# Graph layer with linear attention on one core: the key product by 64x64 pairs, one exponential, and edge indices made early

**Trace summary.** One profiled execution on the slowest core, in us unless ns is written; L12 is line 12 of the kernel. 1 busy time (PEld: TensorE's weight loads), 2 busy tenths in 40 slices (PEclk: granted clock), 3 DMA queues, 4 the chain that ended last, 5 costly groups with the idle time before them and its releaser, 6 DMA issues.

```text
span 2748.8 us, 49206 instructions
## 1 busy us (share of the span) xinstructions
PE 2621.1 (95%) x18350; PEld 1585.4 (58%) x18350; DVE 2291.4 (83%) x5243; ACT 1273.0 (46%) x1821; POOL 382.5 (14%) x595
## 2 busy tenths in 40 slices
PE   5799999869999999999999999999999999999996
PEld 4788888734555555555555555555555555555554
DVE  6678888758888888888888888888888888888884
ACT  1688888644343434434343443434343443434341
POOL 2124433100110101011010101011010101001010
PEclk9899999979999999999999999999999999999998
DMA  9985555536656565666656565665656566665642
GB/s 296 364 290 157 154 153 153 155 73 142 134 135 146 123 154 123 150 127 146 139 130 152 119 152 128 149 130 139 141 129 154 122 148 131 145 138 132 149 95 44
DMA packets 736703, 408.19 MB, mean 149 GB/s; under 512 B 678702, under 2 KB 678702, under 8 KB 736376
## 3 DMA queue, kind: packets, MB, share of 16 engines
q1 hardware_dynamic: 720072, 342.59, 53.3%
q10 hardware_dynamic: 10672, 41.94, 3.8%
q0 software_dynamic: 5760, 20.97, 3.4%
HBM read 146.38 MB, written 93.39 MB: 87 GB/s over the span
## 4 chain that ended last, share of the span: by engine, by line
PE 82%; DVE 8%; DMA 3%; issue 3%; ACT 2%; POOL 1%; DVEq 0%; ACTq 0%; SPq 0%; POOLq 0%
PE ps L950 20%; PE ps L953 19%; PE ps L952 19%; PE ps L959 4%; PE ps L960 4%; PE ps L961 4%; DMA agg_rows<-xn,e_idx 2%; PE ps L979 2%; PE ps L871 2%; DVE stats L1117 1%; PE ps L1005 1%; PE ps L887 1%; DVE mreg L1177 1%; PE ps L989 1%; PE ps L991 1%
## 5 line engine op out<-in xcount | busy, mean ns | idle before, releaser
L950 PE MATMUL ps<-w_hi,zreg 128*128 128x512 f16 x1264 | 482.5, 382 | 1.2 <-DMA zreg<-greg 1.2
L952 PE MATMUL ps<-w_lo,zreg 128*128 128x512 f16 x1264 | 480.6, 380 | 0.0
L953 PE MATMUL ps<-w_hi,zreg 128*128 128x512 f16 x1264 | 480.6, 380 | 0.0
L952 PE MATMUL ps<-mreg,zreg 128*128 128x512 f16 x1264 | 479.1, 379 | 0.0
L953 PE MATMUL ps<-mreg,zreg 128*128 128x512 f16 x1264 | 479.1, 379 | 0.0
L950 PE MATMUL ps<-mreg,zreg 128*128 128x512 f16 x1264 | 479.0, 379 | 0.0
L753 ACT ACTIVATE greg<-greg,sc 128x1024 f16<-128x1024 f32 x79 | 90.7, 1148 | 435.5 <-DVE greg L1405 435.5
L594 POOL TENSOR_TENSOR phi<-phi,z 128x1024 f32<-128x1024 f32 x79 | 151.3, 1915 | 854.0 <-DVE z L1394 854.0
L724 ACT ACTIVATE xn<-zreg,mv 128x1024 f32<-128x1024 f32 x79 | 98.0, 1241 | 331.4 <-POOL mv L590 331.4
L762 ACT ACTIVATE exb<-exb 128x73 f32<-128x73 f32 x79 | 21.0, 266 | 478.1 <-DVE exb L1322 478.1
L950 PEld LDWEIGHTS ps<-w_hi,zreg 128*128 128x128 f16 x1264 | 123.6, 98 | 157.3 <-issue 21.7
(11 more groups left out here) (267 smaller groups left out, 5529.0 us busy)
## 6 DMA issues: line engine op xcount, KB each, us to landing
xreg<-in_x_dram SPq DMA_DIRECT2D x156, 512.0 KB, 4.2
greg<-agg_rows SPq DMA_DIRECT2D x78, 512.0 KB, 5.1
out_dram<-zreg SPq DMA_DIRECT2D x78, 512.0 KB, 3.5
agg_rows<-zreg ACTq DMA_DIRECT2D x10, 2048.0 KB, 15.0
agg_rows<-zreg ACTq DMA_DIRECT2D x16, 1024.0 KB, 5.4
zreg<-in_L_gnn_W_dram SPq DMA_DIRECT2D x1, 4096.0 KB, 14.0
agg_rows<-zreg ACTq DMA_DIRECT2D x1, 4096.0 KB, 13.9
zreg<-in_L_mix_Wo_dram SPq DMA_DIRECT2D x2, 1536.0 KB, 9.6
```

The source lines that it names most:

```text
L950: pe.matmul(bank(4 + h), lhs[:, c, :], u_hi[:, c, cols], start=(quarter == 0 and c == 0), stop=False)
L952: pe.matmul(bank(4 + h), lhs[:, c, :], u_lo[:, c, cols], start=False, stop=False)
L953: mm = pe.matmul(bank(4 + h), lhs[:, C + c, :], u_hi[:, c, cols], start=False, stop=(quarter == 3 and c == C - 1))
```

**Old kernel.**

| what | value |
|---|---|
| time, median of 3 runs (lowest to highest) | 2752.17 us (2751.41 to 2753.34) |
| profiled execution: its time, its span | 2751.19 us, 2748.8 us |
| busy share of the span: TensorE, VectorE, ScalarE, GpSimd | 95%, 83%, 46%, 14% |
| pass 1 in the span | about 105 to 510 us |
| tiles of pass 1 between 200 and 500 us | 53, so 5.66 us a tile |
| tiles 1 to 13, without edges | about 4.45 us a tile |
| VectorE operations in the edge steps that form the index | 0.15 to 0.35 us each, 1.66 us together for three tiles |
| ScalarE in pass 1: pass for the negative part of k, exponential, each for one half | 0.58 us, 0.63 us |
| TensorE, edge products | about 1.95 us for three tiles |

**Task.**

```python
xn = layernorm(x)                       # rows
# graph part: h = xn @ W.T + b; out[src] += norm * h[dst], with self loops
# attention part, per head, over all 10000 rows:
k = einsum('bhsd,hde->bhse', xn, Wk)
v = einsum('bhsd,hde->bhse', xn, Wv)
phi_k = elu(k) + 1.0
kv = einsum('bhsd,bhse->bhde', phi_k, v)
k_sum = phi_k.sum(axis=2)
# phi_q = elu(q) + 1; ctx = phi_q @ kv / (phi_q . k_sum + eps); mix = ctx @ Wo
x = x + graph(xn) + mix
x = x + ffn(layernorm(x))               # a gated feed-forward with 8 experts, top 2
```

**Modification.** The product for k of a tile is made per head, as 64x64 products on the upper and the lower half of the rows, into one bank for each half; a product of ones adds 1 to every element first, so the bank holds k+1. ScalarE takes one exponential of the bank with bias -1 where it took a negated relu and an exponential, and VectorE forms max(min(exp(k), 1), k+1) where it formed max(k, 0) + exp(min(k, 0)). The transposed tile gets two buffers and the normalised one four; TensorE transposes the next tile ahead of the key-value product, and statistics run three tiles ahead. The target index of each edge is made for four edge tiles at a time in tiles 1 to 5, where each edge tile made its own; the scatter of the sums is issued one step earlier. The loops of pass 1 are written out.

```diff
--- before.py
+++ after.py
@@ -14,6 +14,7 @@
 RING = 3
+XSLOTS = 4
@@ -96,7 +97,7 @@
     P1_A = (NT - P1_FIRST - RING * ET - 4) // RING
-    assert P1_A >= 1 and ET % 2 == 0 and ET >= 6
+    assert P1_A >= 1
@@ -142,8 +143,9 @@
         xn1 = [mreg[:, 3 * D + s * XNW:3 * D + (s + 1) * XNW].rearrange("p (c f) -> p c f", c=C)
-               for s in range(RING)]
-        ex1 = mreg[:, 3 * D + 3 * XNW:4 * D + 3 * XNW]
+               for s in range(XSLOTS)]
+        one16 = mreg[:, 7 * D + 64:7 * D + 64 + HALF].bitcast(F16).rearrange("p (k n) -> p k n", k=2)
+        ex1 = ns[:, :, :].rearrange("p k n -> p (k n)").bitcast(F32)
@@ -173,7 +175,8 @@
         phi = sb("phi", [P, D])
-        x1T = phi[:, :].rearrange("p (c n) -> p c n", c=C)
+        x1Tb = nT[:, :, :].rearrange("p k n -> p (k n)").bitcast(F32)
+        x1T = [t[:, :].rearrange("p (c n) -> p c n", c=C) for t in (phi, x1Tb)]
@@ -194,7 +197,7 @@
         same = sb("same", [P, P])
-        same_t = sb("same_t", [P, P])
+        lower = xT[:, :, :].rearrange("p k n -> p (k n)").bitcast(F32)[:, 0:4 * P].rearrange("p (t e) -> p t e", t=4)
@@ -216,9 +219,10 @@
         mvt = sb("mvt", [P, NT, 2])
-        e_dst = sb("e_dst", [P, 1], I32)
-        e_idx = sb("e_idx", [P, 1], I32)
-        e_sc = sb("e_sc", [P, 8])
+        e_dup = sb("e_dup", [P, ET])
+        e_idx = sb("e_idx", [P, ET], I32)
+        e_sc = sb("e_sc", [P, 1])
+        neg1 = sb("neg1", [P, 1])
@@ -289,10 +293,9 @@
         kexp_done = sem("kexp_done")
-        k_neg = sem("k_neg")
...
         kv_done = sem("kv_done")
-        e_cols = sem("e_cols")
+        e_index = sem("e_index")
@@ -344,32 +347,14 @@
-
-            for t in range(P1_FIRST):
+            for t in range(P1_BEFORE):
                 step(Tile(t))
-            with eng.Fori(0, P1_A) as i:
+            for e in range(ET):
                 for u in range(RING):
-                    step(Tile(P1_FIRST + u, i))
-            first = P1_FIRST + RING * P1_A
-
-            def period(e, tile):
-                for u in range(RING):
-                    edge(e, u)
-                    step(tile + u)
-                edge(e, RING)
-
-            def at(e):
-                period(Edges(e), Tile(first + RING * e))
-
-            at(0)
-            at(1)
-            with eng.Fori(1, ET // 2 - 1) as i:
-                for k in range(2):
-                    period(Edges(k, i), Tile(first + RING * k, i * 2))
-            at(ET - 2)
-            at(ET - 1)
-            for t in range(first + RING * ET, NT):
+                    edge(Edges(e), u)
+                    step(Tile(P1_BEFORE + RING * e + u))
+                edge(Edges(e), RING)
+            for t in range(P1_LAST, NT):
@@ -387,10 +372,12 @@
         PREP_OHN = PREP_DIST + 2 * len(GROUPS) + 3
-        PREP_ALL = PREP_OHN + 4
+        PREP_ALL = PREP_OHN + 4 + XSLOTS
+        E_GROUPS = ET // 4
+        E_INDEXED = 3 * E_GROUPS + 4
...
         GATE_EXP, GATE_N = 9, 27
-        E_STATS, E_SCALED, E_N = 10, 12, 13
+        E_STATS, E_SCALED, E_N = 4, 6, 6
@@ -537,43 +524,45 @@
             rstd1(Tile(1))
+            rstd1(Tile(2))
...
             def step(t):
-                if (t + 2).within(NT):
-                    rstd1(t + 2)
+                if (t + 3).within(NT):
+                    rstd1(t + 3)
...
 
-                pool.wait_ge(e_cols, e.n + 1)
+                pool.wait_ge(idx_loaded, 32)
...
                     out=xe[e.slot], out_offset=None, in_=x,
-                    in_offset=bass.IndirectOffsetOnAxis(ap=e_dst[:, :].bitcast(U32), axis=0),
+                    in_offset=bass.IndirectOffsetOnAxis(ap=dst_i[:, e.n:e.n + 1].bitcast(U32), axis=0),
...
                 first, more = e.i is None and e.base == 0, e.i is not None or e.base + 1 < ET
-                if part == 0 and more:
-                    fetch(e + 1, 1 if first else e.n * 2)
+                if part == 0:
+                    if more:
+                        fetch(e + 1, 1 if first else e.n * 2)
+                    if not first:
+                        scatter(e.n, e.n * 2 + (1 if more else 0))
...
                     pool.tensor_tensor(e_mv[:, 1:2], e_mv[:, 1:2], mhalf[:, 0:1], ALU.pow).then_inc(e_rstd, 1)
-                    if not first:
-                        scatter(e.n, e.n * 2 + (1 if more else 0))
...
                 pool.wait_ge(e_out_act, n)
-                pool.wait_ge(e_chain, n * E_N)
+                pool.wait_ge(e_index, E_INDEXED)
...
                 pool.indirect_dma_start(
-                    out=agg, out_offset=bass.IndirectOffsetOnAxis(ap=e_idx[:, :].bitcast(U32), axis=0),
+                    out=agg, out_offset=bass.IndirectOffsetOnAxis(ap=e_idx[:, n - 1:n].bitcast(U32), axis=0),
@@ -636,41 +625,37 @@
 
-            def negative_exp(o, i, negated, done, count):
-
-                act.activation(o, i, ACT.Relu, scale=-1.0).then_inc(negated, 1)
-                act.wait_ge(negated, count)
-                act.activation(o, o, ACT.Exp, scale=-1.0).then_inc(done, 1)
...
                 act.wait_ge(rstd1_ready, count_of(t, 2, 2))
-                wait(act, kv_done, count_of(t - RING, 1, 1))
+                wait(act, kv_done, t.n - XSLOTS + 1)
                 m = mv[t.slot]
-                act.activation(xn1[t.slot][:, :, 0:P], xin[t.slot][:, :].rearrange("p (c f) -> p c f", c=C),
+                act.activation(xn1[t.n % XSLOTS][:, :, 0:P], xin[t.slot][:, :].rearrange("p (c f) -> p c f", c=C),
...
                     act.wait_ge(x1_turned, count_of(t, 2, h + 1))
-                    wait(act, k_done, count_of(t - 1, 2, h + 1))
-                    act.activation(x1T[:, h * CH:(h + 1) * CH, :].rearrange("p c n -> p (c n)"), bank(h),
+                    wait(act, k_done, count_of(t - 2, 2, 2))
+                    act.activation(x1T[t.n % 2][:, h * CH:(h + 1) * CH, :].rearrange("p c n -> p (c n)"), bank(h),
...
             normal(Tile(0))
+            normal(Tile(1))
...
                 if (t + 1).within(NT):
-                    normal(t + 1)
+                    turn(t + 1)
+                if (t + 2).within(NT):
+                    normal(t + 2)
...
                     wait(act, phik_ready, count_of(t - 1, 2, h + 1))
-                    negative_exp(ex1[:, h * HALF:(h + 1) * HALF], bank(2 + h), k_neg, kexp_done, count_of(t, 2, h + 1))
-                if (t + 1).within(NT):
-                    turn(t + 1)
+                    act.activation(ex1[:, h * HALF:(h + 1) * HALF], bank(2 + h), ACT.Exp, bias=neg1[:, 0:1])\
+                       .then_inc(kexp_done, 1)
@@ -862,14 +847,14 @@
                     for c in range(CH):
-                        mm = pe.transpose(wide(h, P, c), xn1[t.slot][:, h * CH + c, 0:P], ident[:, :])
+                        mm = pe.transpose(wide(h, P, c), xn1[t.n % XSLOTS][:, h * CH + c, 0:P], ident[:, :])
...
                     mm = pe.matmul(bank(4 + c // 3)[:, (c % 3) * (P + 1):(c % 3 + 1) * (P + 1)],
-                                   phi1[t.slot][0:rows, c * P:(c + 1) * P], xn1[t.slot][0:rows, c, :],
+                                   phi1[t.slot][0:rows, c * P:(c + 1) * P], xn1[t.n % XSLOTS][0:rows, c, :],
@@ -878,17 +863,22 @@
             def step(t):
+                if (t + 1).within(NT):
+                    turn(t + 1)
...
                     keyval(t - 2, P)
-                for h in range(2):
-                    pe.wait_ge(x1T_ready, count_of(t, 2, h + 1))
-                    wait(pe, phik_ready, count_of(t - 1, 2, h + 1))
-                    for c in range(CH):
-                        mm = pe.matmul(wide(2 + h, P, c), x1T[:, h * CH + c, :], wkbd[:, h * CH + c, :],
-                                       start=True, stop=True)
-                    mm.then_inc(k_done, 1)
-                if (t + 1).within(NT):
-                    turn(t + 1)
+                pe.wait_ge(x1T_ready, count_of(t, 2, 2))
+                wait(pe, phik_ready, count_of(t - 1, 2, 2))
+                halves = [slice(i * DH, (i + 1) * DH) for i in range(2)]
+                for i, rows in enumerate(halves):
+                    pe.matmul(bank(2 + i), one16[rows, 0, 0:P], one16[rows, 1, :], start=True, stop=False,
+                              skip_group_check=True)
+                for c in range(C):
+                    for i, rows in enumerate(halves):
+                        mm = pe.matmul(wide(2 + i, DH, c), x1T[t.n % 2][rows, c, :], wkbd[rows, c, rows],
+                                       start=False, stop=(c == C - 1), skip_group_check=True)
+                        if c == C - 1:
+                            mm.then_inc(k_done, 1)
@@ -1158,12 +1148,16 @@
             do(dve.tensor_tensor(rowsum[:, :], bank(3)[:, 0:NT], dis2[:, :], ALU.add))
-            for s in range(RING):
+            for s in range(XSLOTS):
                 do(dve.memset(xn1[s][:, :, P:P + 1], 1.0))
+            do(dve.memset(one16[:, 0, :], 1.0))
+            do(dve.memset(one16[:, 1, :], 1.0 / DH))
+            do(dve.memset(neg1[:, :], -1.0))
...
```

(54 more changed lines are left out.)

**Predicted.** The prediction took TensorE to bound the edge tiles of pass 1. Savings of 45 us there, 4 in the six tiles behind and 3 in the first 13 sum to 52 us, giving 2700 us, range 2676 to 2722.

**Outcome.** Change in run time: +0.19%.

| | kernel before | kernel after |
|---|---|---|
| time, median of 10 runs (lowest to highest) | 2752.31 us (2749.51 to 2754.77) | 2757.13 us (2753.99 to 2761.08) |
| ratio, 95% interval | | 1.0019 [1.0011, 1.0027] |
| span of the profiled execution | 2748.8 us | 2753.5 us |
| k of one tile on TensorE, ones included, start to next product | 1.79 us | 2.05 to 2.09 us |
| tile with edges, mean of 48 | 5.67 us | 5.48 us |

The account below looks back on a forecast made before the run.

Parts of the forecast that it names:

- The overlap: Pass 1, k: float32 products on both halves of the rows run together, as pass 2's pairs do at 34 ns for two.
- The ones: Pass 1, k: the added products of ones were to need 0.2 us a tile.
- the halving: Pass 1, k: 16 pairs at half of 112 ns need 0.9 us; with ones 1.1, saving 0.7 a tile.
- a tile would take 4.9 us: Pass 1, tiles with edge work: 4.9 us a tile in place of 5.66, 0.75 saved on 60 tiles, 45 us.
- forecast 4.2: Pass 1, edge tiles: VectorE holds about 4.7 us a tile and loses 0.55, so 4.2 plus its waits.
- 45 forecast: Pass 1, the 60 tiles with edge work: 0.75 us saved on each, 45 us in all.
- the first 13 tiles were to gain 3 us: Start of pass 1: little gain since DMA engines are busy 0.97 of the time; 3 us, index work included.
- the sum: Whole kernel: 45 us from edge tiles, 4 from the six behind, 3 from the first 13, 52 us saved.
- The tail: End of pass 1: the six tiles behind the edge tiles were to give 4 us.
- The way in which it would be slower: Pass 1, k: unoverlapped float32 halves at 112 ns each; k 3.8 us, tile 7.3, about 2888 us; chance of slower 0.04.

**Why the prediction was wrong.**

**The main cause: k did not get shorter.** The prediction took the 34 ns in which two float16 products of 64 columns pass in pass 2 and saw in it that the halves of the rows overlap. Then it gave a pair of float32 halves half of the 112 ns of an instruction with 128 streamed columns, since it streams 64. It came to 0.9 us for k and 0.2 us for the ones, 1.1 us in place of 1.79. The overlap was right: two halves start 3 to 4 ns apart. The ones came out as sized (0.23 us). The step that failed is the halving: a pair still took 112 ns, and k's products 1.82 to 1.86 us, 2.05 to 2.09 with the ones. With half the streamed columns a pair stayed at 112 ns; with 64 loaded tokens in place of 128 it fell to 58. So the load of 128 columns of stationary operand sets the pace of these float32 pairs; half the rows and half, or a quarter, of the streamed columns did not shorten it. The term was worth 0.7 us saved a tile; with the ones it came out as 0.3 us lost, a difference of 1.0 us on each of 79 tiles. With whole blocks of 128x128 put back and the rest of the change kept, the kernel took 1.0003 of the kernel before, where the prediction's reasoning would have it 40 to 55 us slower than the kernel after.

The Trainium skill, in "TensorE: Matmul & The Clock Gate", section "LDWEIGHTS (loading the stationary operand)", says that the time of a load goes by the columns of the stationary operand and not by its rows. The section "Weight-path perf modes — Fast Weight Load (FWL) and DoubleRow" says that the fast load is not for float32. The runs agree: at 64 rows and 128 loaded columns a float32 pair takes 112 ns and a float16 pair 34 (24 pairs in 0.81 us), and with 64 loaded columns the float32 pair takes 58. By the first section's figure a load of 128 columns is estimated at 107 ns and one of 64 at 53, near the 112 and 58 measured.

**k explains about half of the distance.** With four of the eight pairs k with the ones costs 1.16 us, about the 1.1 of the forecast, and that kernel took 2726.68 us in one execution: 24 us less than the kernel before, where 52 were forecast. Of the 28 missing, 12 are lost in the start and the first 13 tiles and 14 in the tiles with edges (some 4 of these because k was 1.16 us and not 1.1). They stay lost although k is short.

**Nearly right: a tile would take 4.9 us if k took 1.1.** In that run the edge tiles took 5.08 us on average. TensorE waits there 0.83 us for VectorE's scaled rows, once in three tiles. Outside of that average it waits 4.37 us once, where the first scatter waits until the output rows are zeroed. VectorE fell to 4.12 us a tile, forecast 4.2. It no longer waits for the scatter, as it did before for 1.8 us in one of three tiles. Two readings of the trace of before were off. The key-value product was given its recorded duration, 1.95 us; from start to start it is 1.79, so 5.10 us a tile were work and 0.56 gaps, not 5.26 and 0.4. And the scatter with VectorE's work, not TensorE, made the chain in the edge tiles. In the kernel after they are off the chain, and an edge tile fell from 5.67 to 5.48 us although TensorE had more to do: 11 us gained, 45 forecast. How much of this the earlier scatter gave, and how much the single exponential, the early index or the second buffers, no run separates.

**Wrong: the first 13 tiles were to gain 3 us; they and the start lost 16.** The prediction held them back by the DMA engines, but in the kernel before TensorE was busy there for 51.31 of 52 us, and there was no gap to fill. So the longer k shows in full: 4.86 us in place of 4.45, 4.9 us on 12 tiles. Of these 0.41 us about 0.26 is k with the ones (2.05 for 1.79), and the rest is that the transposes and the key-value product hand over later (0.93 for 0.87 us, 1.88 for 1.79). The index work (2.6 us on VectorE in five tiles) makes VectorE the bound there; without it those tiles took 3.0 us less and the kernel 5.0. The other 8 us stand ahead of the first key-value product. TensorE stands idle for 4.08 us, until ScalarE has normalised tile 0, for which VectorE's constants come last. Then it stands idle for 2.20 us, while ScalarE normalises tile 1 before it copies tile 0's transposes. The granted clock was 0.50 from 108 to 124 us (the lower level, 1.2 GHz), and k of a tile took 3.5 us. With TensorE kept busy through the two gaps the mean clock there was 0.89, the first key-value product started 3.9 us earlier and the profiled span was 3.5 us shorter. Of the rest 0.9 us are transposes that only changed their place, and some 3 us go with the new order of the first steps, which no run undid. Of these costs the sum had only the index work, inside the 3 us of gain.

**The tail was to gain 4 us and gained 1.1**, of which 0.9 is again the transposes that changed their place. The spacing of products 72 to 75 rose from 4.45 to 4.87 us, as in the other tiles without edges. In the last three tiles TensorE's waits for phi fell from 3.1 to 1.1 us.

**The way in which it would be slower** was named with a wrong condition: float32 halves that do not overlap, 112 ns for each, 2888 us. The halves overlap, and the pair as a whole costs 112 ns. The case that happened was not weighed: both halves run together and still take the time of a whole product. So k costs what it did, and the ones' 0.2 us a tile is nearly hidden by the gain in the edge tiles.

Open: the slow stretch of the clock was seen in the one profiled execution of each kernel, and it was shorter, 108 to 118 us, in the kernel with whole blocks, which has the same start. The ratios 1.0019 and 1.0003 come from two sets of runs whose intervals just overlap; that the pairs save nothing is shown, that they cost time is not.

**What to carry to other kernels.**

Before a product is cut into pieces on parts of the array, price the piece by both of its sides: what it streams and what it loads, for its own data type. A float16 neighbour says nothing of float32, and two pieces that run together can still take as long as the whole. The price of work moved from a late stage to an early one depends on who bounds the early one: 33 us of VectorE taken out of 60 edge tiles went in as 13 us in five early tiles that had no room for it, and cost 3 to 5 us there. And read the chain of waits of the stretch, not only the busy shares: before, it ran through the scatter and VectorE, although TensorE was the busiest engine.

**What the runs showed of the hardware.**

- Pairs of float32 products with 64 rows, one on each half of the array: the halves start 3 to 7 ns apart, and a pair takes 112 ns with 128 loaded and 64 streamed columns, 112 ns with 128 and 32, 58 ns with 64 and 64. At the lower clock the first kind took 216 ns (3.45 us for 16 pairs).
- A float16 pair with 128 loaded and 64 streamed columns takes 34 ns (24 pairs in 0.81 us).
- Two float16 products of 512 columns on the two halves of the rows took 0.23 us together; two of full height took 0.43.
- Taking the 0.23 us of ones away took only 0.12 off a tile: the first loads of k had been made while they ran.
- After idle gaps of 4.08 and 2.20 us, with TensorE busy for 1.07 us in between, the granted clock was 0.50 from 108 to 124 us; with seven products of zeros in the gaps its mean was 0.89.
